# Causal attention: four heads of a narrow diagonal block in one exponential, waits taken apart, output transposes spread over steps

### What is the reference?

```python
# first block
scores = einsum('bhqk,bhsk->bhqs', q, k) * scale
scores = where(tril(ones((S, S))), scores, -inf)
attn_out = einsum('bhqs,bhsk->bhqk', softmax(scores), v)
x = layernorm(x + einsum('hdv,bhsv->bsd', o_w, attn_out))
# second block
attn = softmax(einsum('bqhd,bkhd->bhqk', q, k) / sqrt(hd))
attn_out = einsum('bhqk,bkhd->bqhd', attn, v)
moe_out = sum over the top 2 of 8 experts of gate * (x @ W_expert + b_expert)
x = layernorm(x + attn_out + moe_out)
```

### Which lines change?

In the causal layer a diagonal block of 256 or 128 queries becomes one unit in place of two: its four heads lie in one pair of score banks, each bank in two halves of 256 columns, and one exponential and one mask cover all four heads. A round then has 72 units in place of 80. The order of the first eight blocks of a round differs in two places. A step of TensorE waited for both units of its block before it sent scores ahead; now it waits for each unit by itself where one of the units next in line is not 1,024 elements long. The four transposes of an output tile, which stood together behind the values of the step after the tile's last block, are now sent ahead of the values two steps behind that block and later: two in each of two steps in the causal layer, one in each of four steps in the other layer.

```diff
+HALF = QT // 2
 TURNS = 3
 RAW = 5
-EARLY = 1
...
-        out = [edge[0][0], edge[0][1], below[1][0], below[1][1], edge[0][2], below[1][2], edge[0][3], below[1][3]]
+        out = [edge[0][0], edge[0][1], edge[0][2], below[1][0], edge[0][3], *below[1][1:]]
...
-    NH = 2 * NQ
-    assert TURNS * NH % NSC == 0 and NH % NPR == 0
+    off = lambda t, kb: max(0, kb - SUB * t) * P if causal else 0
+    units = [(n, pairs) for n, (t, kb) in enumerate(quads)
+             for pairs in (((0, 1),) if off(t, kb) >= HALF else ((0,), (1,)))]
+    NU = len(units)
+    of_quad = [[u for u, (m, _) in enumerate(units) if m == n] for n in range(NQ)]
+    full = lambda u: off(*quads[units[u % NU][0]]) in (0, HALF)
+    edge = [causal and kb >= SUB * t for t, kb in quads]
+    masks_to = [sum(len(of_quad[m]) for m in range(n + 1) if edge[m]) for n in range(NQ)]
+    assert TURNS * NU % NSC == 0 and NU % NPR == 0
...
+    turn_parts = [[] for _ in range(NQ)]
+    for t in range(NT):
+        for p in range(SUB):
+            n = last_quad[t] + 2 + (p // 2 if causal else p)
+            turn_parts[n % NQ].append((n // NQ, t, p))
+    EARLY = max(n for n in range(NQ) for round, _, _ in turn_parts[n] if round) + 1
+    turned_at = [max(round * NQ + n for n in range(NQ) for round, v, _ in turn_parts[n] if v == t) for t in range(NT)]
...
+                        for u, (n, pairs) in enumerate(units):
+                            if edge[n]:
+                                pool.wait_ge(probs_ready, at(r, NU, u + 1))
                                 pool.sem_inc(mask_due, 1)
-                                part = prob[:, u % NPR, :, off(t, kb):off(t, kb) + P]
-                                nc.gpsimd.affine_select(part, part, [[0, 2], [1, P]], ALU.is_ge, 0.0, base=0,
+                                w0 = off(*quads[n])
+                                part, steps = prob[:, u % NPR, :, w0:w0 + P], [[0, 2], [1, P]]
+                                if len(pairs) == 2:
+                                    both = prob[:, u % NPR, :, :].rearrange("p e (h c) -> p e h c", h=2)
+                                    part, steps = both[:, :, :, w0 - HALF:w0 - HALF + P], [[0, 2], [0, 2], [1, P]]
+                                nc.gpsimd.affine_select(part, part, steps, ALU.is_ge, 0.0, base=0,
...
+                def columns(n, pairs, pair):
+                    w0 = off(*quads[n])
+                    return slice(w0, QT) if len(pairs) == 1 else slice(pair * HALF + w0 - HALF, (pair + 1) * HALF)
...
+                    for pair in pairs:
+                        for e in range(2):
+                            rows = slice(e * PAIR, e * PAIR + ROWS + 1)
+                            last = nc.tensor.matmul(ps[:, sc + e, columns(n, pairs, pair)],
+                                                    kst[rows, pair, kb * P:(kb + 1) * P],
+                                                    qst[rows, pair, t * QT + w0:(t + 1) * QT], start=True, stop=True)
...
+                    if edge[n]:
+                        pe.wait_ge(masked, at(r, masks_to[-1], masks_to[n]))
                     for j in range(G):
+                        u = next(u for u in of_quad[n] if j // 2 in units[u][1])
                         last = nc.tensor.matmul(ps[32 * j:32 * j + VW, 6 + t % 2, w0:QT], vt[:, kb, j, :],
-                                                prob[:, (2 * n + j // 2) % NPR, j % 2, w0:QT],
+                                                prob[:, u % NPR, j % 2, columns(n, units[u][1], j // 2)],
                                                 start=n == first_quad[t], stop=n == last_quad[t])
...
-                def o_turn(r, t):
-                    pe.wait_ge(o_copied, at(r, NT, t + 1))
-                    for s in range(SUB):
-                        last = nc.tensor.transpose(ps[:, 6 + t % 2, s * P:(s + 1) * P], o_sb[:, t % 2, s * P:(s + 1) * P],
-                                                   k.ident[:, :])
-                    last.then_inc(o_turned, 1)
+                def o_turn(r, t, p):
+                    if p == 0:
+                        pe.wait_ge(o_copied, at(r, NT, t + 1))
+                    last = nc.tensor.transpose(ps[:, 6 + t % 2, p * P:(p + 1) * P], o_sb[:, t % 2, p * P:(p + 1) * P],
+                                               k.ident[:, :])
+                    if p == SUB - 1:
+                        last.then_inc(o_turned, 1)
...
-                def step(r, turn, n, final=False):
-                    pe.wait_ge(probs_ready, at(r, NH, 2 * n + 2))
-                    for half in range(2):
-                        ahead(r, turn, 2 * n + NSC + half, final)
+                        scores(r + 1, (turn + 1) % TURNS, u - NU)
+                def step(r, turn, n, final=False, first=False):
+                    mine = of_quad[n]
+                    for u in mine:
+                        if u == mine[0] and len(mine) == 2 and not full(u + 2):
+                            pe.wait_ge(probs_ready, at(r, NU, u + 1))
+                        elif u == mine[0]:
+                            pe.wait_ge(probs_ready, at(r, NU, mine[-1] + 1))
+                        elif not full(u + 1):
+                            pe.wait_ge(probs_ready, at(r, NU, u + 1))
+                        ahead(r, turn, u + NSC, final)
+                    for round, t, p in turn_parts[n]:
+                        if not (first and round):
+                            o_turn(r - round, t, p)
                     values(r, n)
...
-                    if n - EARLY in last_quad:
-                        o_turn(r, last_quad.index(n - EARLY))
...
+                    for u, (n, pairs) in enumerate(units):
+                        w0 = off(*quads[n])
+                        then = units[u - NPR][0] - (NQ if u < NPR else 0)
+                        act.wait_ge(pv_done, at(r, NQ, then + 1))
+                        act.wait_ge(scores_ready, at(r, NU, u + 1))
+                        sc = 2 * ((turn * NU + u) % NSC)
+                        to, of = prob[:, u % NPR, :, w0:QT], ps[:, sc:sc + 2, w0:QT]
+                        if len(pairs) == 2:
+                            to, of = (x.rearrange("p e (h c) -> p e h c", h=2)[:, :, :, w0 - HALF:HALF]
+                                      for x in (prob[:, u % NPR, :, :], ps[:, sc:sc + 2, :]))
+                        nc.scalar.activation(to, of, ACT.Exp, scale=SCALE).then_inc(probs_ready, 1)
```

More of the change, by code:

```diff
@@ L691, in attend @@
     R = B * NG
-    off = lambda t, kb: max(0, kb - SUB * t) * P if causal else 0
+    turn_parts = [[] for _ in range(NQ)]
[5 more added lines that the diff above has]
+    turned_at = [max(round * NQ + n for n in range(NQ) for round, v, _ in turn_parts[n] if v == t) for t in range(NT)]
     with ExitStack() as ctx:
@@ L798, in _ @@
                 def _(pool):
-                    pool.sem_inc(masked, 2 * NKB)
+                    pool.sem_inc(masked, masks_to[-1])
                     with rounds(k, mybir.EngineType.Pool, R) as r:
[L801 to L805, removed]
+                        for u, (n, pairs) in enumerate(units):
+                            if edge[n]:
+                                pool.wait_ge(probs_ready, at(r, NU, u + 1))
                                 pool.sem_inc(mask_due, 1)
-                                part = prob[:, u % NPR, :, off(t, kb):off(t, kb) + P]
-                                nc.gpsimd.affine_select(part, part, [[0, 2], [1, P]], ALU.is_ge, 0.0, base=0,
+                                w0 = off(*quads[n])
[4 more added lines that the diff above has]
+                                nc.gpsimd.affine_select(part, part, steps, ALU.is_ge, 0.0, base=0,
                                                         channel_multiplier=-1).then_inc(masked, 1)
@@ L828, in _ @@
             def _(pe):
-                pe.sem_inc(scores_ready, NH)
+                pe.sem_inc(scores_ready, NU)
                 pe.sem_inc(pv_done, NQ)
@@ L832, in _ @@
                 pe.wait_ge(ones_set, 2)
+                def columns(n, pairs, pair):
+                    w0 = off(*quads[n])
+                    return slice(w0, QT) if len(pairs) == 1 else slice(pair * HALF + w0 - HALF, (pair + 1) * HALF)
                 def scores(r, turn, u):
-                    n, half = u // 2, u % 2
+                    n, pairs = units[u]
                     t, kb = quads[n]
                     w0 = off(t, kb)
-                    if n == first_quad[t] and half == 0:
+                    if n == first_quad[t] and u == of_quad[n][0]:
                         pe.wait_ge(q_loaded[t], at(r, 16 * NQD, 16 * NQD))
-                    if n == first_of_chunk[kb // SUB] and half == 0:
+                    if n == first_of_chunk[kb // SUB] and u == of_quad[n][0]:
                         pe.wait_ge(kv_loaded[kb // SUB], at(r, 16 * NKD, 16 * NKD))
[L843 to L847, removed]
+                    sc = 2 * ((turn * NU + u) % NSC)
[5 more added lines that the diff above has]
```

(53 more changed lines are left out.)

### Where does the old version spend its time?

How to read it: one execution, slowest core, us unless ns; L and a number is a source line. 1 busy time by engine, 2 the same in 40 slices (tenths; PEclk the granted TensorE clock), 3 DMA queues, 4 the chain that set the end, 5 groups by cost and what they waited for, 6 DMA issues and landing times. The chain is left out here.

```text
span 4001.6 us, 72512 instructions
## 1 busy us (share of the span) xinstructions
PE 3597.7 (90%) x24512; PEld 1430.3 (36%) x24512; DVE 897.5 (22%) x2342; ACT 3184.1 (80%) x3771; POOL 338.4 (8%) x660
## 2 busy tenths in 40 slices
PE   6649998898999879999989999999999999999997
PEld 5532222222222267877752222222222222222222
DVE  3330001100000058888860000100011000100001
ACT  3339999999999912222129999999999999999998
POOL 2201111211111100000000000000000000000000
PEclk8879999999999989999989999999999999999999
DMA  5662221212121122322220111111011111111110
GB/s 174 200 171 74 57 73 48 67 43 68 46 64 50 31 70 79 88 75 87 71 80 27 28 38 40 53 36 29 23 45 46 38 34 38 38 30 38 34 34 22
DMA packets 257078, 239.08 MB, mean 60 GB/s; under 512 B 156793, under 2 KB 167553, under 8 KB 256641
## 3 DMA queue, kind: packets, MB, share of 16 engines
q1 hardware_dynamic: 254464, 226.58, 20.8%
q0 software_dynamic: 2304, 8.39, 0.6%
HBM read 140.50 MB, written 94.37 MB: 59 GB/s over the span
## 5 line engine op out<-in xcount | busy, mean ns | idle before, releaser
L922 ACT ACTIVATE prob<-ps 128x1024 f32<-128x1024 f32 (+3 forms) x3328 | 2929.2, 1067 | 87.4 <-PE ps L846 59.0
L859 PE MATMUL ps<-prob,v_keys 128*17 128x512 f32 (+2 forms) x13312 | 1673.2, 574 | 5.1 <-POOL prob L808 3.9
L846 PE MATMUL ps<-q_stack,k_stack 49*128 49x512 f32 (+3 forms) x6656 | 1183.1, 434 | 256.7 <-ACT prob L922 100.1
L846 PEld LDWEIGHTS ps<-q_stack,k_stack 49*128 49x128 f32 x6656 | 498.8, 185 | 1594.1 <-ACT prob L922 1526.8
L976 DVE COPY o_sb<-ps 128x512 f32<-128x512 f32 x128 | 88.5, 691 | 2461.1 <-PE ps L859 2461.1
L859 PEld LDWEIGHTS ps<-prob,v_keys 128*17 128x17 f32 x13312 | 220.8, 95 | 572.7 <-issue 534.6
L808 POOL TENSOR_SCALAR_AFFINE_SELECT prob<-prob 128x256 f32<-128x256 f32 x512 | 213.1, 416 | 959.7 <-ACT prob L922 952.4
L1414 DVE SCALAR_TENSOR_TENSOR x<-ps,comb,x 128x256 f32<-128x256 f32 x464 | 223.4, 482 | 31.5 <-PE ps L90 11.2
L90 PE MATMUL ps<-we_high,x1t_high 128*128 128x512 f32 x512 | 207.7, 406 | 7.4 <-DVE x L1414 7.4
L90 PE MATMUL ps<-we_low,x1t_high 128*128 128x512 f32 x512 | 202.1, 395 | 0.0
L1271 ACT ACTIVATE x1t_high<-ps 128x512 fp32r<-128x512 f32 x32 | 17.4, 595 | 214.4 <-PE ps L1158 214.4
(11 more groups left out here) (121 smaller groups left out, 2054.1 us busy)
## 6 DMA issues: line engine op xcount, KB each, us to landing
q_parts<-part SPq DMA_DIRECT2D x128, 256.0 KB
k_parts<-part SPq DMA_DIRECT2D x128, 256.0 KB
k_stack<-k_parts SPq DMA_DIRECT2D x256, 128.0 KB, 2.8
q_stack<-q_parts SPq DMA_DIRECT2D x256, 128.0 KB
v_ones<-v SPq DMA_DIRECT2D x128, 136.0 KB, 4.5
v_keys<-v_ones SPq DMA_DIRECT2D x128, 136.0 KB, 3.1
k_stack<-k_parts SPq DMA_DIRECT2D x256, 64.0 KB, 2.7
q_stack<-q_parts SPq DMA_DIRECT2D x256, 64.0 KB
```

Of the source, the lines that this page charges most:

```text
L846: last = nc.tensor.matmul(ps[:, sc + e, w0:QT], kst[rows, half, kb * P:(kb + 1) * P], qst[rows, half, t * QT + w0:(t + 1) * QT], start=Tru ...
L859: last = nc.tensor.matmul(ps[32 * j:32 * j + VW, 6 + t % 2, w0:QT], vt[:, kb, j, :], prob[:, (2 * n + j // 2) % NPR, j % 2, w0:QT], start= ...
L922: nc.scalar.activation(prob[:, u % NPR, :, w0:QT], ps[:, sc:sc + 2, w0:QT], ACT.Exp, scale=SCALE).then_inc(probs_ready, 1)
```

### How fast was the old version?

| | |
|---|---|
| time, median of 3 runs | 4006.32 us (4004.49 to 4006.35) |
| the profiled execution | 4003.18 us, span 4001.6 us |
| granted TensorE clock, mean | 0.977 |
| TensorE busy | 3597.7 us, 90% |
| ScalarE busy | 3184.1 us, 80% |
| VectorE busy | 897.5 us, 22% |
| GpSimd busy | 338.4 us, 8% |
| exponentials of both layers | 3328 instructions, 2929.2 us |

### Did it help?

Change in run time: -1.5%.

The changed kernel took 3942.81 us (median of 4 runs, 3940.52 to 3945.13), the kernel before beside it 4005.40 us (3999.56 to 4006.35). The ratio is 0.9847 with a 95% interval of 0.983 to 0.9864: faster by 1.5%.

The account below looks back on a forecast made before the run. The prediction took ScalarE's exponentials to bound both attention layers. It summed 27 + 24 + 10 = 61 us off 4006 us, likeliest 3945 us, range 3915 to 3985 us.

Parts of the forecast that it names:

- Fewer, longer exponentials save 27 us: Causal layer: merging pairs of 512 and of 256 elements saves ScalarE 17 and 10 us, 27 us in all.
- The gaps behind the narrow blocks give back 24 of 59 us: Causal layer: of some 59 us of idle time ahead of exponentials, about 24 us are taken back.
- A longer unit in reserve and a wait for each unit end the gaps: Causal layer: a merged unit is a longer reserve, a pair waited for apart sends scores sooner; together about 24 us.
- Spreading the transposes gives 10 us in the layer without a mask: Second layer: one transpose a step nearly fits beside the exponentials; 10 us, out of 19.1 us of ScalarE idle time.
- The longer mask costs nothing: Merged causal blocks: the mask covers twice the elements, but two units of reserve keep ScalarE busy; counted as nothing.
- the forecast's way to a slower kernel: Values wait for the mask in 128 merged blocks, lone transposes outcost the batch, TensorE bounds; about 4030 us, slower 0.06.

### Why the forecast time came out, and which of its steps did not

The forecast was 3945 us, and 3942.81 us were measured. The main cause of the gain is the merging of the narrow diagonal blocks' exponentials in the causal layer: with that part alone the kernel took 3938.33 us against 4000.85 us, a ratio of 0.9844, the same as the whole change's 0.9847; with all of the change but that part it took 3997.64 us, a ratio of 0.9991 whose interval (0.9982 to 1.0001) holds no change. That last run is a sum as well: its causal rounds were 17 us shorter in all and the other layer 7.3 us, and it lost 18 us at the four places where TensorE's loop goes back (rounds of 70.1 to 73.6 us in place of 67.5), as told below. Of the 4.70 us that the whole change takes off a round of the causal layer, merging alone takes 4.04.

On the profiled spans the 58.1 us are 33.5 us of exponential work and 22.6 us of ScalarE's idle time in the causal layer and 7.9 us in the other layer, less 5.9 us elsewhere; the forecast had 27, 24 and 10. That the total came within 3 us is in part luck: one term was right in size and cause, one was met by two misses of opposite sign, one had about the right size from the wrong source, and the 5.9 us were not in it.

- *Fewer, longer exponentials save 27 us.* Right. With merging alone the exponentials of the causal layer were busy 1016.1 in place of 1044.3 us: 28.2 us for 128 instructions less, 0.22 us each. In the whole change it is 33.5 us; the change without merging takes off 5.8 us of it by itself (1038.5). The Trainium skill, "ScalarE: Activation LUTs", section "What ACT_TABLE_LOAD costs", gives an ACTIVATE with immediate scale and bias as 186 ns and 0.833 ns for each element of a row, and an overlap of about 93 ns for two back to back; an estimate from that fixed part is 12 to 24 us for the 128. The trace agrees on the single ones (0.388 us for 256 elements and 0.617 us for 512, against 0.399 and 0.612 by the Trainium skill); the saving measured lies above the estimate, and the measurement decides.
- *The gaps behind the narrow blocks give back 24 of 59 us.* The net is right, 22.6 us (idle time 60.2 to 37.6 us), but it is made of two sizes that the forecast did not have. With TensorE's loop, whose body is three rounds, cut at another step and the work in the same order, ScalarE's idle time in the causal layer was 16.0 us: the change gives back 44.2 us, nearly twice the forecast. The forecast counted only the four gaps of 0.4 us a round; the shorter ones closed too, and a round fell from 68.57 to 63.87 us, its idle time from 3.4 to 0.8 us. The other side was missing from it: 21.6 us of new idle time at the four times that the loop goes back to its start. With the other cut the causal layer took 1025.9 instead of 1048.4 us and the kernel 3919.35 us.
- *A longer unit in reserve and a wait for each unit end the gaps.* The first is what carries it. Merging alone took 4.04 us off a round and ended all four gaps behind its 128-wide blocks. Without merging, the waits taken apart, the new order and the spread transposes together took 1.04 us off and left these gaps at 0.40 us. On top of merging the waits are worth 0.64 us a round, 10 us in the layer: with them taken back, beside the other cut, it went from 1025.9 to 1035.8 us. The new order was not tried by itself.
- *Spreading the transposes gives 10 us in the layer without a mask.* Measured: 7.9 us, 1896.0 to 1888.1. Every kernel run with the transposes in one piece stands at 1895 us or more there, every one with them spread between 1888 and 1893. The reason, that one transpose nearly fits beside the exponentials, holds in part, and the idle time that it was to come from was the wrong place. Of the 19.1 us of idle time, 14.3 stood around the layer's first units (8.1 of them ahead of the first exponential) and at the loop's last turn, where no transpose is. What the batch cost is mostly hidden in the records of the exponentials: by the starts of single ones in the trace, the distance behind four transposes was 1.31 in place of 0.91 us, of which 0.07 us shows as idle. Spread, it is 0.98 us four times, so 0.31 in place of 0.40 us for a tile. A round fell from 118.05 to 117.60 us, 7 us over 16.
- *The longer mask costs nothing.* Right in size. It takes 0.64 us for twice the elements that took 0.41 us, and with merging alone TensorE waited 3.9 us for GpSimd in the causal layer, as before. The reason given, that two units in reserve cover such a wait, was not put to the test: TensorE's waits in the changed kernel have no row for GpSimd at all. So the forecast's way to a slower kernel, the values waiting for the long mask in all 128 merged blocks, did not occur.
- *What was not counted.* A step is one block's turn of scores, transposes and values on TensorE. Spreading the transposes moved the place where the loop goes back from behind step 0 to behind step 2, since a tile's last transposes now fall into the next round. That is how a part that gives about 8 us in one layer and nothing in the rounds of the other (63.87 us on average with it and without) took away over 20: with the transposes in one piece the causal layer took 1027.3 us in place of 1048.4 and the kernel 3927.17 us, less than the whole change.

Open: what makes the wait where the loop goes back (below), and why the stage between the layers took 5.3 us longer after the change. It did so with merging alone as well (696.7 us) and less with the loop cut at another step (694.6 us), and not without merging (691.7 us). It was not followed further.

### What carries over to other kernels?

When an engine is fed from a reserve counted in units, the shortest unit sets how long the reserve lasts: make short units into long ones before tuning the waits around them. A change that lets work of one round spill into the next also moves the loop's cut; look at the timeline where the loop goes back, and try another step there, since it costs no work. A forecast whose total is met can still be two errors that cancel, so compare the steady round and the loop ends separately, and check that the round you compare is one that most rounds are like.

### What did the runs show of the hardware?

The wait at a loop end is TensorE waiting for nothing that the profile shows ("issue"), 11.2 us in four waits of 2.1 to 3.6 us. In the changed kernel's timeline of TensorE it stands between the values of step 2 and the scores of step 3, and what follows runs slowly:

```profile
495.92 0.63 PE L885 MATMUL ps<-prob,v_keys 128*17 128x256 f32 x8
500.10 0.74 PE L870 MATMUL ps<-q_stack,k_stack 49*128 49x512 f32 x4 [3.55 <-issue]
500.76 1.87 PE L885 MATMUL ps<-prob,v_keys 128*17 128x512 f32 x8
```

By stretch, in the same kernel (length, busy of PE, PEld, DVE, ACT and POOL, granted clock, DMA share, GB/s):

```profile
496.50:500.10 3.60, 0.05 (x5) 0.01 (x1) 0.25 (x1) 0.00 (x0) 0.64 (x1) 1.00 0.89 158
500.10:503.90 3.80, 3.80 (x24) 1.00 (x24) 0.00 (x0) 2.43 (x3) 0.00 (x0) 0.60 0.62 125
...
890.30:900.70 10.40, 10.40 (x48) 2.67 (x48) 0.69 (x1) 6.84 (x7) 0.23 (x1) 0.52 0.37 93
```

During the wait the DMA engines are busy to 0.89 of the time, and after it the granted clock is down to 0.5 to 0.6, close to the level of 1.2 GHz: eight value matmuls take 1.87 to 1.91 us in place of 1.05. It fell behind the shortest waits too: behind the ones of 2.17 and 2.12 us it was 0.56 and 0.52. The wait of 3.6 us thus grows to gaps of 4.22 and 0.83 us on ScalarE, and at the third loop end, where the slow clock lasts 10 us, the gaps of ScalarE add up to 6.4 us (3.08, 1.06, 0.26, 1.05 and 0.94).

That the wait is the fetch of the loop's first instructions is argued, not shown. The Trainium skill, "Runtime: NRT & Kernel Launch", section "Instruction fetch mechanics", says that a taken branch to code outside the loaded pages has to wait for a DMA of the target page. The traces agree as far as they go: the waits stand only at loop ends, and behind step 2 the two longest (3.55 and 3.33 us) stand where the DMA engines were busy to 0.90 and 0.75, the two shorter ones (2.17 and 2.12 us) at 0.72 and 0.41. They do not show the fetch itself, and DMA traffic alone does not make the wait. In the three kernels whose loop goes back behind step 0 the DMA engines were busy to 0.66 to 0.84 over the 2.3 us around each loop end, and TensorE's timeline has no wait there. Behind step 6 it waited 1.73 us at the first loop end, at a DMA share of 1.08, and behind step 26 there is no wait at the cut, at a share of 0.03 or less. And with the waits for the units taken back, in causal code only, rounds of the other layer with a loop end took 118.2 to 118.8 us in place of 117.6. What of it is the traffic and what the place of the loop in the program is left open.
